# Two stages of a graph network block: expert jobs in another order, and each block's combination placed among them

**Profiler page.** How to read it: one execution, slowest core, us unless ns; L and a number is a source line. 1 busy time by engine, 2 the same in 40 slices (tenths; PEclk the granted TensorE clock), 3 DMA queues, 4 the chain that set the end, 5 groups by cost and what they waited for, 6 DMA issues and landing times. The chain is left out here.

```text
span 3036.2 us, 53143 instructions
## 1 busy us (share of the span) xinstructions
PE 2610.6 (86%) x14909; PEld 2201.8 (73%) x14909; DVE 1707.9 (56%) x5377; ACT 1444.7 (48%) x4050; POOL 1784.7 (59%) x1939
## 2 busy tenths in 40 slices
PE   2999998999887999699940999999988888879998
PEld 2877778888776887588840666666677777768887
DVE  6733235787665567333346566657667766633333
ACT  4122222553222554233346978879757766422222
POOL 5777777777774355343456777777777777600000
PEclk9999999999999999799975999999899999989999
DMA  7464446777773775333347454445456655532222
GB/s 231 118 191 146 138 141 195 232 223 233 211 226 116 221 236 170 105 97 93 97 129 226 130 140 129 139 127 140 125 155 198 182 169 159 162 104 79 70 79 57
DMA packets 294756, 464.30 MB, mean 153 GB/s; under 512 B 91113, under 2 KB 227218, under 8 KB 293388
## 3 DMA queue, kind: packets, MB, share of 16 engines
q1 hardware_dynamic: 211638, 238.37, 26.5%
q0 software_dynamic: 81216, 221.98, 25.2%
q10 hardware_dynamic: 1632, 0.79, 0.1%
HBM read 349.16 MB, written 111.83 MB: 152 GB/s over the span
## 5 line engine op out<-in xcount | busy, mean ns | idle before, releaser
L2496 POOL DMA_INDIRECT g_got<-xm_d,idx x782 | 757.6, 969 | 250.6 <-issue 218.7
L880 POOL DMA_INDIRECT g_got<-xn_d,idx x702 | 678.3, 966 | 229.5 <-issue 211.5
L2135 PE MATMUL ps<-g_hotw,g_got 128*128 128x128 f32 (+11 forms) x3128 | 438.7, 289 | 210.5 <-DMA g_got<-xm_d,idx 202.4
L2135 PEld LDWEIGHTS ps<-g_hotw,g_got 128*128 128x128 f32 x3128 | 410.2, 199 | 277.1 <-DMA g_got<-xm_d,idx 234.5
L1279 PEld LDWEIGHTS ps<-g_hot,g_got 128*128 128x128 f32 x2808 | 351.5, 194 | 108.0 <-DMA g_got<-xn_d,idx 78.0
L1279 PE MATMUL ps<-g_hot,g_got 128*128 128x120 f32 (+4 forms) x2808 | 370.7, 279 | 58.5 <-DMA g_got<-xn_d,idx 57.8
L2545 ACT ACTIVATE g_hotw<-g_hot,g_wr 128x16 f32<-128x16 f32 (+8 forms) x1308 | 299.4, 309 | 37.6 <-DVE g_hot L587 37.3
L1479 POOL TENSOR_TENSOR p_ln_rs<-p_ln_pre,neg_half 125x2 f32<-125x2 f32 x50 | 35.2, 703 | 459.3 <-DVE p_ln_pre L1474 459.3
L2051 POOL DMA_INDIRECT z_d<-p_yj,p_to x108 | 121.9, 1129 | 204.7 <-DVE p_to L2084 182.9
L2967 ACT ACTIVATE p_hid<-ps,p_b 128x250 f32<-128x250 f32 x200 | 82.9, 466 | 252.0 <-PE ps L2928 251.9
L2028 PE MATMUL ps<-gin_hid,p_wj 128*128 128x256 f32 x864 | 197.5, 382 | 0.9 <-ACT gin_hid L1971 0.8
(11 more groups left out here) (371 smaller groups left out, 4921.4 us busy)
## 6 DMA issues: line engine op xcount, KB each, us to landing
h_d<-gin_hid SPq DMA_DIRECT2D x23, 1000.0 KB, 5.1
gin_hid<-h_d SPq DMA_DIRECT2D x23, 1000.0 KB
p_xr<-jobs_d SPq DMA_DIRECT2D x54, 258.0 KB, 2.8
g_got<-xm_d,idx POOLq DMA_INDIRECT x782
g_got<-xn_d,idx POOLq DMA_INDIRECT x702
p_wj<-z_d SPq DMA_DIRECT2D x50, 224.0 KB
q_d<-g_qo SPq DMA_DIRECT2D x25, 250.0 KB
g_xa<-xn_d SPq DMA_DIRECT2D x50, 125.0 KB
```

The costliest lines, as they stand in the source:

```text
L880: landed.start(e.indirect_dma_start(got[:, k % (2 * GB), :], None, xn_d[0:N, :], bass.IndirectOffsetOnAxis(ap=idx[:, HT + k:HT + k + 1], a ...
L2135: mm = e.matmul(to, rows[j][:, c * P:(c + 1) * P], hotw[:, j, c * w:4 * w].unsqueeze(1).broadcast_to([P, r, n]), start=(j == 0), stop=(j = ...
L2496: landed.start(e.indirect_dma_start(got[:, 2 * (g % GB) + j, :], None, xm_d[0:N, :], bass.IndirectOffsetOnAxis(ap=idx[:, 2 * g + j:2 * g + ...
```

**Old kernel.**

| what | value |
|---|---|
| median of three runs | 3044.79 us (3042.98 to 3048.15) |
| the profiled execution | 3037.74 us, of which the span from the first to the last instruction is 3036.2 us |
| granted TensorE clock, mean | 0.948 of full speed |
| PE busy | 2610.6 us, 86% of the span |
| DVE, ACT, POOL busy | 1707.9, 1444.7, 1784.7 us |
| jobs of stage p6 on PE | about 1248 to 1557 us of the span |
| combination of stage p6 | about 1562 to 1648 us, PE at rest |

**Computes.**

```python
rh = relu(features @ router_w1 + router_b1)
expert_logits = softmax(rh @ router_w2 + router_b2)
top_w, top_i = top_k(expert_logits, 2)
routing_weights = softmax(top_w)
h1 = relu(features @ expert_w1[e] + expert_b1[e])          # for every expert e
h2 = relu(h1 @ expert_w2[e] + expert_b2[e])
expert_out = h2 @ expert_w3[e] + expert_b3[e]
combined = sum over the two chosen e of routing weight * expert_out
...
x = x + combined
xn = layernorm(x)      # every gather of the second layer reads xn
```

**Patch.** The job list is no longer sorted by expert but by the first block that has rows in the job, and within a block by expert. For this DVE's list code is new: it counts from `sofar`, per tile pair and expert, how many jobs have begun (`need`), finds for each of 54 jobs (now one job per partition) the block where it begins (`hot`), the expert (`expert`) and the row, and PE turns the two columns into rows for all partitions by a product with the identity (`lists`). `READY[m]` is an upper bound, a constant, on how many jobs hold any row of the first m+1 blocks: 7, 9, 11 and so on by two to 45, then 46, 48, 50, 52, 54.

The second part of p6 is gone. Its functions stand in one `timeline` with those of the jobs: for block m, on each engine, at step READY[m] plus a lag, behind the jobs' functions of that step. SP's wait for all scatters is now a wait, per block, for the scatters of the first READY[m] jobs. The blocks come in the order ORDER5. `z` has a buffer of its own with four places (five before), and `acc` lies where the weights of an earlier stage were.

```diff
+READY = [min(NJ, (2 * BN * (m + 1) + NE0 * (JOB - 1)) // JOB) for m in range(NB)]
+ROUND = float(2 ** 23)
...
 # p5, PE, at the end
-                    e.matmul(ps[:, 6, 0:NE0], ones[0:TN, :], sofar[:, NT, :], start=True, stop=True)\
-                     .then_inc(s_count, 1)
+                    e.matmul(ps[:, 6, 0:(NT + 1) * NE0], ones[0:TN, :], sofar[:, :, :].rearrange("p k x -> p (k x)"),
+                             start=True, stop=True).then_inc(s_count, 1)
+                    e.wait_ge(s_lists, 1)
+                    e.matmul(ps[:, 7, 0:2 * NJ], ones[0:NJ, :], lists[:, :, :].rearrange("p k j -> p (k j)"),
+                             start=True, stop=True).then_inc(s_listed, 1)
...
 # p5, DVE, at the end
-                    step(e.tensor_copy(count[:, :], ps[:, 6, 0:NE0]))
-                    step(e.tensor_tensor(tail[:, :], count[:, :], region[:, :], ALU.add))
+                    step(e.tensor_tensor(tail[0:TN, :], after[:, NT, :], region[0:TN, :], ALU.add))
                     e.sem_inc(s_tail, 1)
...
+                    for k, one in ((0, row), (1, expert)):
+                        step(e.tensor_scalar(lists[:, k, :], ident[0:NJ, 0:NJ], one[0:NJ, 0:1], None, ALU.mult))
+                    e.sem_inc(s_lists, 1)
+                    e.wait_ge(s_listed, 1)
+                    step(e.tensor_copy(job_row[:, :], ps[:, 7, 0:NJ]))
...
 # p6
-            WB, XB, YB, ZB, AB = 3, 4, 4, 5, 4
+            WB, XB, YB, ZB, AB = 3, 4, 4, 4, 4
...
+            z = ph.sb("z", [TN, ZB, 2, 2, D])
+            acc = w2[0:TN, :, :].rearrange("p (r t) f -> p r t f", t=2)
...
+            JOBS = every(0, 1, NJ)
+            LAST_STEP = NJ + 12
...
 # SP
-                    pipeline(e, NJ, [(load, 0)], loop=False)
-                    for u in range(YB):
-                        y_out.wait(e, u, (NJ - 1 - u) // YB)
...
+                    def load_z(m):
+                        for u in range(YB):
+                            y_out.wait(e, u, (READY[m] - 1 - u) // YB)
+                        mixed.wait(e, m - ZB, "b1")
...
-                    pipeline(e, NB, [(load_z, 0), (store, ZB - 1)], loop=False)
+                    timeline(LAST_STEP, (JOBS, [(by_half(load), 0)]), (READY, [(store, 11), (load_z, 6)]))
...
 # ACT
-                    pipeline(e, NJ, [(relu(1, h2), 2), (relu(0, h1), 1), (copy_x, 0)], loop=False)
...
-                    pipeline(e, NB, [(normed, 3), (deviation_of, 2), (gate_first, 0)], loop=False)
+                    timeline(LAST_STEP, (JOBS, [(by_half(relu(1, h2)), 2), (by_half(relu(0, h1)), 1), (by_half(copy_x), 0)]),
+                             (READY, [(normed, 7), (deviation_of, 6), (gate_first, 4)]))
...
 # POOL
-                    pipeline(e, NJ, [(send, 0)], loop=False)
...
-                    pipeline(e, NB, [(first_gate, 0)], loop=False)
+                    timeline(LAST_STEP, (JOBS, [(by_half(send), 3)]), (READY, [(first_gate, 5)]))
...
 # DVE
-                    pipeline(e, NJ, [(add_b3, 3), (address, 1), (prepare, 0)], loop=False)
...
-                    pipeline(e, NB, [(mix, 0), (shift_of, 1), (stats_of, 0)], loop=False)
+                    timeline(LAST_STEP, (JOBS, [(by_half(add_b3), 3), (by_half(address), 1), (by_half(prepare), 0)]),
+                             (READY, [(mix, 6), (shift_of, 7), (stats_of, 6)]))
```

More of the change, by code:

```diff
@@ L62 @@
 BATCHES = [*((b, b + 2) for b in range(0, NB - 7, 2)), *((b, b + 1) for b in range(NB - 7, NB))]
+READY = [min(NJ, (2 * BN * (m + 1) + NE0 * (JOB - 1)) // JOB) for m in range(NB)]
+assert all(a < b for a, b in zip(READY, READY[1:])) and READY[-1] == NJ
+ROUND = float(2 ** 23)
 RING = 12
@@ L1542, in gps_kernel @@
             slots = ph.sb("slots", [P, 2, NT], I32)
[L1543 to L1552, removed]
+            NS = NB + 1
+            part = ph.sb("part", [TN, NS, NE0])
+            need = ph.sb("need", [TN, NS, NE0])
+            fresh = ph.sb("fresh", [TN, NB, NE0])
+            total = ph.sb("total", [TN, NS])
+            passed = ph.sb("passed", [TN, NS + 1])
+            hot = ph.sb("hot", [TN, NS])
+            among = ph.sb("among", [TN, NE0, NS])
+            new = ph.sb("new", [TN, NE0])
+            below = ph.sb("below", [TN, 1])
+            lower = ph.sb("lower", [TN, NE0, NE0])
+            upto_x = ph.sb("upto_x", [TN, NE0])
+            gone = ph.sb("gone", [TN, NE0 + 2])
+            mine = ph.sb("mine", [TN, NE0 + 1])
+            value = ph.sb("value", [TN, NE0 + 1])
+            expert = ph.sb("expert", [TN, 1])
+            row = ph.sb("row", [TN, 1])
+            lists = ph.sb("lists", [NJ, 2, NJ])
             tail = ph.sb("tail", [P, NE0], I32)
@@ L1884, in _ @@
[L1884 to L1895, removed]
+                    step(e.tensor_scalar(part[:, :, :], after[:, 0:NT + 1:2, :], 1.0 / JOB, 0.5 - 0.5 / JOB,
+                                         ALU.mult, ALU.add))
@@ new lines, in _ @@
+                    step(e.tensor_scalar(part[:, :, :], part[:, :, :], ROUND, None, ALU.add))
+                    step(e.tensor_scalar(need[:, :, :], part[:, :, :], -ROUND, None, ALU.add))
+                    step(e.tensor_reduce(total[:, :], need[:, :, :], AX, ALU.add))
+                    step(e.tensor_scalar(passed[:, 0:NS], total[:, :], token[:, 0:1], None, ALU.is_le))
+                    step(e.tensor_tensor(hot[:, :], passed[:, 0:NS], passed[:, 1:NS + 1], ALU.subtract))
+                    step(e.tensor_tensor(among[:, :, :], need[:, :, :].rearrange("p k x -> p x k"),
+                                         hot[:, :].unsqueeze(1).broadcast_to([TN, NE0, NS]), ALU.mult))
@@ new lines, in _ @@
+                    step(e.tensor_reduce(value[:, 0:NE0], among[:, :, :], AX, ALU.add))
+                    step(e.tensor_tensor(fresh[:, :, :], need[:, 1:NS, :], need[:, 0:NB, :], ALU.subtract))
+                    step(e.tensor_tensor(among[:, :, 0:NB], fresh[:, :, :].rearrange("p k x -> p x k"),
+                                         hot[:, 0:NB].unsqueeze(1).broadcast_to([TN, NE0, NB]), ALU.mult))
+                    step(e.tensor_reduce(new[:, :], among[:, :, 0:NB], AX, ALU.add))
+                    step(e.tensor_reduce(below[:, :], value[:, 0:NE0], AX, ALU.add))
@@ new lines, in _ @@
+                    step(e.tensor_tensor(value[:, NE0:NE0 + 1], token[:, 0:1], below[:, :], ALU.subtract))
+                    step(e.tensor_tensor(lower[:, :, :], upto[0:TN, :, :],
+                                         new[:, :].unsqueeze(1).broadcast_to([TN, NE0, NE0]), ALU.mult))
+                    step(e.tensor_reduce(upto_x[:, :], lower[:, :, :], AX, ALU.add))
+                    step(e.tensor_scalar(gone[:, 1:NE0 + 1], upto_x[:, :], value[:, NE0:NE0 + 1], None, ALU.is_le))
+                    step(e.tensor_reduce(expert[:, :], gone[:, 1:NE0 + 1], AX, ALU.add))
```

96 lines of the change are left out of this document (48 added, 48 removed).

**Estimate beforehand.** PE bounds the jobs of p6, while the combination leaves PE idle for 70 us. Moving it beside the jobs gives 70.0 + 0 + 0, so 3044.8 - 70 = 2975 us, range 2967 to 2996.

**Outcome.** Faster: a run takes 2.4% less time than it did.

The changed kernel takes 2974.85 us (median of eight runs, 2970.02 to 2977.81); the kernel before, run beside it, takes 3046.44 us (3042.98 to 3053.34). The ratio is 0.9762, with a 95% interval of 0.9751 to 0.9772: 71.6 us less, where 70 were forecast. The profiled execution took 2977.93 us, with a span of 2976.3 us. Three executions of the whole study took far longer than all others of their kernel (13441 and 3565 us of the kernel before, 6027 us of one experiment), and the ratios and intervals are made without them.

The account below looks back on a forecast made before the run.

Parts of the forecast that it names:

- The seam, 70.0 us: End of p6: only the last block follows the last scatter, 11.6 us from load to normalization, so 70.0 us less.
- the upper bound of 72: End of p6: up to 72 us gained, since the first block of before had 20 loads around it instead of 4.
- the prediction's mark: Sign of being right: PE idle between its last third layer and the next stage some 35 us instead of 105.
- The jobs' stretch, 0: Jobs of p6: the combination's work fits the gaps of ACT, POOL, DVE and SP; 0 us, at most 30.
- The table load: ACT, moved from the seam to step 13: 1.28 us once, 1.98 with root and scaling in a 2.57 gap; 0.
- the rival with 3005 us: Jobs of p6: PE loses up to 1.2 us per block to ACT or DVE, 30 us in all; chance 0.11.
- The new wait for rows, 0: ACT's scaling: rows land 2.0 to 3.6 us before it, PE feels nothing for 5.2 to 6.8 us of lateness; 0.
- The rival that ends on the slow side: ACT waits for rows at the scaling, 5.62 us per block, 140 us, 3115; needs some 13 us landing; chance 0.04.
- POOL and DVE beside each other: Jobs of p6: rival that POOL and DVE exclude each other, 13.5 us per block instead of 11.24, 3032; chance 0.03.
- Transfers: Jobs of p6: combination's traffic adds 0.18 to a DMA share of 0.31, rows land later by tenths of a microsecond.
- The list, 0: End of p5: DVE's longer list ends 3.3 us later, covered by landing of padding and scatters; 0, else 3.3 us.
- A mark that missed: Start of p6: a sign of being wrong was p6 starting later than 1245.

Follow-up runs that it names:

- the order alone: Changed kernel with its new job list and buffers, but the combination put back behind the last job: 3045.1 us, 0.9996 of the kernel before.
- The two ACT experiments: Changed kernel with four, then eight more 125x256 ACT instructions before each normalization: 2987.5 us (0.9800) and 3052.1 us (1.0018).
- the kernel with two steps sooner: Changed kernel with ACT's scaling of each block two steps earlier: 3153.8 us, 1.0343 of the kernel before.
- the second profile of before: The kernel before, unchanged, profiled again: 3042.7 us, one run.
- The expectation that failed: Expected 2993 us for the changed kernel with its combination 16 steps late, 11 blocks behind the last job; measured 3012.3 us, 0.9888 of the kernel before.
- one step sooner: Changed kernel with ACT's scaling of each block one step earlier: 2974.3 us, 0.9767 of the kernel before.

**Why the prediction was right, point by point.**

- **What bounds it.** Two stages with different limits, jobs bound by PE and a combination without PE: the order alone (0.9996) shows that the gain is their overlap.
- **The seam, 70.0 us.** Counted from the last scatter, the last normalization comes 13.0 us later instead of 85.2, 72.2 us gained; 0.5 of it are lost between there and the next stage, and p6 is 71.5 us shorter. Only one block is loaded behind the last scatter, as forecast, and the scatter itself stands where it stood, 315.0 us into p6 (314.9 before). Of the block next to the last more was left than the one normalization that the prediction counted, its chain from the scaling on (1562.14 to 1568.02); it cost nothing that shows, as ACT still waited 0.71 us for the last block's rows. The 2.2 us beyond the term are that block's chain: 9.4 us from its loads' issue (1563.52) to its normalization, not 11.6. Of these the rows' way is 0.3 (scaled 4.1 us after the issue, 4.4 before), and the steps behind it the rest: 5.3 us from scaling to normalization where it was 7.2. So the gain came to the upper bound of 72 for another reason than the loads which the prediction named for it: before, the first block's instructions stood among those of the blocks behind it, and DVE's shift alone (L2111) took 1.17 us there, beside POOL's sum, where it takes 0.16 us now. PE's idle time at the seam is 34.66 us, as the prediction's mark had it.
- **The jobs' stretch, 0.** 2.2 us of waiting on PE in 310 us. The busy times per two steps came out as added up: ACT 6.8 us (6.9 forecast), POOL 7.2 (6.9), DVE 6.4 (6.6), each from 50 us of the stretch. The table load stands in step 13, at 1322.50, and the relu behind it still waits for PE. The two ACT experiments turned the claim about place and reserve into a price: 0.4 us per block for four instructions too many, 3.2 for eight. This was the rival with 3005 us. Its 1.2 us per block came from no row; a price of that kind is real once gap and reserve are overrun, and the changed kernel does not get there.
- **The new wait for rows, 0.** The rows land at 3.7 to 4.7 us of the step, one block's at 5.0, where 3.1 to 4.7 were forecast. The rival that ends on the slow side has the right mechanism and place, as the kernel with two steps sooner shows (1.0343), but its price was too low: "PE's clock would not add to it soon" was the step that failed there. It was argued from a stretch with 83% of PE busy and clock 1.00; with pauses of 4.9 us in one piece the clock fell to half behind the one shown, 1.8 us more. And "some 13 us" of landing for a whole lost step does not follow from its own terms: 4.4, 5.2 and 5.62 make 15.2.
- **POOL and DVE beside each other.** The prediction weighed a rule of the Trainium skill, "GPSIMD Engine Reference", section "Key points" (shared SBUF interfaces). In the jobs' stretch POOL's 31.89 and DVE's 28.46 us in 50 leave at least 10.35 us side by side, so full exclusion is out. A send takes 1181 ns on average where it took 1129, both from the groups of all 108: 5.6 us of POOL's time in all, none of it on PE's path. That a send is longer beside a copy, and not as the first of two, shows in the kernel before at the last job: its first send has no copy beside it and takes 0.96 us (1558.34).
- **Transfers.** From 1300 to 1540 us the share went from 0.31 to 0.54, 0.05 more than the 0.18 that were added up. The jobs' rows land in 3.1 us where they took 2.8, tenths as forecast; the scatters' median went from 3.0 us (3.4 in the second profile of before) to 3.8 (3.9), which is more than was meant. Both are hidden.
- **The list, 0.** It ends at 1237.28, relative to the last scatter of stage p5 3.3 us later than before, as worked out, and its cover is larger than needed.
- **A mark that missed.** p6 was not to start later than 1245; it started at 1246.10. Counted from the last scatter of stage p5 that is 12.6 us, and the kernel before has 11.7 and 12.5. The mark was an absolute time of one profile and could not bear what was hung on it.

The expectation that failed, 2.92 us for a block behind the jobs, used a period of the old order for a new one. The prediction itself carries an old duration over only for the last block, 11.6 us, which measured 9.4.

**What to carry to other kernels.**

Where two stages follow each other with different limits, the gain of laying them beside each other is the second stage's length less the latency of one piece, and it is lost or kept by the place of the added instructions on the in-order queues: find the gap in front of each instruction that the limiting engine waits for, and the reserve behind that gap, rather than adding up busy times. A wait put into such a queue needs a distance of whole steps to what it waits for; here one step sooner cost nothing and two cost more than the whole gain. A distance between functions that is free among slow steps becomes the pace once these steps end, so don't carry a period measured in one order over to another.

**What the runs showed of the hardware that was not expected.**

Behind a pause of 4.9 us PE's next eight matmuls ran at half speed (3.66 against 1.89 us), the granted clock of stretches of 50 us fell to 0.83 to 0.89, and the loss was 6.9 us per block. With pauses of 2.6 us, 14 in 240 us against 12 of the others, the clock of the stretches was 0.97. Scatters by the indirect transfer had a median landing of 2.8 to 3.4 us in the three profiles without the overlap (share of the DMA engines 0.31) and 3.8 and 3.9 us in the two of the changed kernel (0.54 and 0.53); the plain row loads landed only 0.3 to 0.4 us later. The share alone does not explain it: with the scaling two steps sooner it is 0.33 and the median 3.9 us. What does stays open.
